# Gathers of the first rows in column parts, fills moved into the first two units, and another gate for the remainder chain

### What does this kernel compute?

```python
e = stack of eight table rows per sample                   # 1024 samples x 8 fields x 1024
x_not = e[:, not_idx]                                      # fields 2, 3
iv = e with e[:, not_idx] = tanh(relu(x_not @ Wn1 + bn1) @ Wn2 + bn2)
v = concat(iv[:, pairs[:, 0]], iv[:, pairs[:, 1]])         # and: (0,1), (2,3); or: (4,5)
and_out, or_out = relu(v @ W1 + b1) @ W2 + b2              # own weights for and, or
rem = sum over the fields in no pair of iv[:, f]           # here fields 6, 7
z = (and_out.sum + or_out.sum + rem) / count
y = three-layer tower on concat(z, dense_ctx)              # 1040 -> 512 -> 256 -> 1
```

### What does the change do?

The rows of the two nots' slots, each gathered whole before, are gathered in three parts: columns 0 to 255 of both slots, then 256 to 511 of both, then 512 to 1023 of both. Each part has its own semaphore and its own list of indices. The fills before unit 0 now cover only the first 256 columns; four others are spread over units 0 and 1, and the early weight splits move. The queue of weight loads waits for the first part of slot 0 ahead of unit 1, and for the second part of slot 1 ahead of unit 3. TensorE's first warm-up has 17 matmuls in place of 23. The broadcast that begins the chain into rem waits for 14 finished units in place of 16.

```diff
--- before.py
+++ after.py
@@ -20,14 +20,18 @@
 VOCAB = [1000, 12500, 12500, 1000, 1000, 1000, 1250, 1250]
 NOTS, ANDS, ORS = 2, 2, 1
 SLOTS = NOTS + 2 * ANDS + 2 * ORS
-L_NOT, L_PAIR, L_REST, LISTS = 0, NOTS, SLOTS, SLOTS + F
+
+NOT_PARTS = ((4, 0, 0), (4, 1, 2), (2, 1, 4))
+L_NOT, L_PAIR = 0, len(NOT_PARTS) * NOTS
+L_REST = L_PAIR + SLOTS - NOTS
+LISTS = L_REST + F
 SKIP = 1 << 20
 
 
 UCOL = 2 * COLS
 RAW, SPLIT = 8, 5
 LAST_PART = 3
-EARLY = {(0, 1): 1, (0, 3): 2, (1, 0): 3}
+EARLY = {(0, -1): 1, (0, 3): 2, (1, 3): 3}
 
 
 
@@ -77,7 +81,7 @@
 BIAS_LOADS = {10: (0, H), 24: (H, BIAS_COLS)}
 SMALL_LOADS_AT = 13
 ZROWS = 16
-WARM_UPS, WARM_BETWEEN, WARM_MORE = 23, 5, 2
+WARM_UPS, WARM_BETWEEN, WARM_MORE = 17, 5, 2
 DIN = DC + 1
 DSTACK = 2 * 32 + DIN
 D_ONES, D_W, D_BIAS, DCOLS = P, 2 * P, 2 * P + T1, 2 * P + T1 + T2
@@ -97,9 +101,9 @@
 
 WHOLE_FROM = 2
 FILLS = (
-    [Fill(-1, -1, "row", 0, 0, blocks=2), Fill(-1, -1, "row", 0, 2, blocks=2),
-     Fill(-1, -1, "row", 1, 0, blocks=1), Fill(-1, -1, "row", 1, 1, blocks=1),
-     Fill(0, 0, "row", 1, 2, blocks=2), Fill(0, 1, "row", 0, FB), Fill(0, 3, "row", 1, FB)]
+    [Fill(-1, -1, "row", 0, 0, blocks=2), Fill(-1, -1, "row", 1, 0, blocks=1), Fill(-1, -1, "row", 1, 1, blocks=1),
+     Fill(0, 2, "row", 0, 2, blocks=2), Fill(0, 3, "row", 1, 2, blocks=2),
+     Fill(1, 1, "row", 0, FB), Fill(1, 3, "row", 1, FB)]
     + [Fill(AT["n2", 1] + u, p, "field", s, 0) for u, p, s in ((1, 1, 2), (2, 0, 4), (2, 1, 5), (3, 0, 3))]
     + [Fill(AT["a1", 0] + u, p, "field", s, FB) for s, (u, p) in zip(FIRST + SECOND, ((2, 1), (2, 3), (4, 1), (4, 3)))]
     + [Fill(AT["a1", 0] + u, 1, "field", s, k) for u, s, k in ((6, 6, 0), (7, 6, FB), (8, 7, 0), (10, 7, FB))]
@@ -118,12 +122,12 @@
 
 PLACE_AT = [AT["n2", 1] - 1] * 4 + [AT["a1", 0] - 1] * 4 + [AT["a1", 0] + d for d in (1, 2, 3, 4)]
 SOURCES_AT = AT["n1", 1]
-PAIR_GATHERS_FROM, OR_GATHERS_FROM, REM_FROM = 3, AT["n2", 0] + 1, AT["a1", 0]
+PAIR_GATHERS_FROM, OR_GATHERS_FROM, REM_FROM = 3, AT["n2", 0] + 1, AT["n2", 1] + 2
 REM_AT = (AT["a1", 1] + 2, AT["a1", 1] + 4)
 PAIRS_AT = {AT["a1", 1] + 1: 0, AT["z", 0] - 1: 1}
 DENSE_AT = AT["n2", 1] + 1
 COUNT_AT = AT["n1", 1] + 2
-PAIR_ROWS_AT = (1, 0)
+PAIR_ROWS_AT = (1, 3)
 UNPAIRED_AT = AT["n1", 1]
 UNPAIRED_FROM = AT["n2", 0] + 4
 
@@ -235,6 +239,7 @@
         warm_ready = sem("warm_ready")
         setup = sem("setup")
         lists_ready, counted = sem("lists_ready"), sem("counted")
+        not_in = [[sem(f"not{s}_part{p}_in") for p in range(len(NOT_PARTS))] for s in range(NOTS)]
         row_in = [sem(f"row_in{s}") for s in range(SLOTS)]
         rem_set, rem_in = sem("rem_set"), sem("rem_in")
         src_ready = sem("src_ready")
@@ -285,8 +290,10 @@
             sp.dma_start(ident[:, :], ident_in).then_inc(ident_in_sem, 16)
 
 
-            sp.wait_ge(row_in[0], 16)
+            sp.wait_ge(not_in[0][0], 16)
             for u in range(1, RAW):
+                if u == 3:
+                    sp.wait_ge(not_in[1][1], 16)
                 load(u)
             for u in range(RAW, UNITS):
                 if u in BIAS_LOADS:
@@ -313,10 +320,15 @@
                     bounds_check=table.shape[0] - 1, oob_is_err=False, compute_op=op).then_inc(where, 16)
 
             pool.wait_ge(lists_ready, 1)
-            for s in range(NOTS):
-                gather(rows[:, s, :], tables, L_NOT + s, row_in[s])
-
-            pool.wait_ge(lists_ready, 2)
+            for p, (pieces, _, k0) in enumerate(NOT_PARTS):
+                if p == 1:
+                    pool.wait_ge(lists_ready, 2)
+                table = tables.rearrange("r (q c) -> (r q) c", q=pieces)
+                cols = slice(k0 * P, k0 * P + H // pieces)
+                for s in range(NOTS):
+                    gather(rows[:, s, cols], table, L_NOT + NOTS * p + s, not_in[s][p])
+
+            pool.wait_ge(lists_ready, 3)
             pool.wait_ge(unit_done, PAIR_GATHERS_FROM)
             for s in range(NOTS, X_HID[0]):
                 gather(rows[:, s, :], tables, L_PAIR + s - NOTS, row_in[s])
@@ -331,7 +343,7 @@
             pool.wait_ge(z_out, 16)
             pool.dma_start(rem[:, :], z_dram.to_broadcast([P, H])).then_inc(rem_set, 16)
 
-            pool.wait_ge(lists_ready, 3)
+            pool.wait_ge(lists_ready, 4)
             for f in range(F):
 
                 if f:
@@ -350,7 +362,8 @@
                 src = rows[:, f.slot, f.k0 * P:(f.k0 + f.blocks) * P]
                 if f.kind == "row":
 
-                    pe.wait_ge(row_in[f.slot], 16)
+                    part = max(p for p, (_, _, k0) in enumerate(NOT_PARTS) if k0 <= f.k0)
+                    pe.wait_ge(not_in[f.slot][part], 16)
                 elif f.kind == "field":
 
                     pe.wait_ge(placed, FIELD_FILLS.index(n) + 1)
@@ -624,7 +637,11 @@
 
                 steps[0] = 2 + NOTS
                 dve.wait_ge(setup, steps[0])
-                dve.tensor_copy(lists[:, L_NOT:L_NOT + NOTS], slot_row[:, 0:NOTS]).then_inc(lists_ready, 1)
+                for p, (pieces, first, _) in enumerate(NOT_PARTS):
+                    ins = dve.tensor_scalar(lists[:, L_NOT + NOTS * p:L_NOT + NOTS * (p + 1)], slot_row[:, 0:NOTS],
+                                            float(pieces), float(first), ALU.mult, ALU.add)
+                    if p != 1:
+                        ins.then_inc(lists_ready, 1)
 
             def pair_rows():
 
@@ -648,7 +665,7 @@
             def unpaired_rows():
 
 
-                dve.wait_ge(lists_ready, 2)
+                dve.wait_ge(lists_ready, 3)
                 add_up(tmp[:, :], is_fld[:, NOTS:SLOTS, :].rearrange("p s f -> p f s"), ALU.max)
                 ts(left[:, :], tmp[:, :], -1.0, 1.0, ALU.mult, ALU.add)
                 tt(tmp[:, :], is_fld[:, 0, :], is_fld[:, 1, :], ALU.max)
```

### What did one profiled run look like?

The page is one execution under the profiler, slowest core; times in us unless marked ns, Lnnn a source line. Parts: engine busy times, 40 slices in busy tenths (PEclk is TensorE's granted clock), DMA queues, the critical chain, the costliest instruction groups (busy, mean ns, idle before and its releaser), DMA issues.

```text
span 177.3 us, 2703 instructions; the slowest of 8 cores (169.5 to 177.3 us)
## 1 busy us (share of the span) xinstructions
PE 164.4 (93%) x1040; PEld 147.9 (83%) x1040; DVE 114.3 (64%) x146; ACT 105.1 (59%) x137; POOL 25.4 (14%) x22
## 2 busy tenths in 40 slices
PE   6959799999999999999999999999995399999984
PEld 5738799998888899999988888999995278888982
DVE  3213995845883984646649999947000899999730
ACT  2224776609659778566499787543435129878621
POOL 0400018202200100033035030404030000000000
PEclk9999999999999999999999999999999669999999
DMA  5599999999999999974546899999937079998000
GB/s 109 165 263 243 322 348 320 298 278 335 344 336 328 274 338 272 209 232 158 188 146 234 270 293 295 319 343 336 269 112 118 0 254 335 288 312 353 0 0 0
DMA packets 13128, 42.71 MB, mean 241 GB/s; under 512 B 2650, under 2 KB 2795, under 8 KB 13116
## 3 DMA queue, kind: packets, MB, share of 16 engines
q1 hardware_dynamic: 10636, 37.82, 65.8%
q0 software_dynamic: 2480, 4.73, 12.2%
HBM read 46.73 MB, written 0.00 MB: 264 GB/s over the span
## 4 chain that ended last, share of the span: by engine, by line
PE 86%; DMA 5%; issue 4%; DVE 2%; ACT 1%; POOL 1%; POOLq 0%; DVEq 0%
PE acc_ps L461 14%; PE acc_ps L462 14%; PE acc_ps L463 14%; PE acc_ps L389 13%; PE acc_ps L391 13%; PE acc_ps L390 13%; PE fill_ps L362 5%; DMA rows<-tables,lists 4%; DMA num_sb<-numbers 1%; DVE wsp L672 1%; POOL rows L310 1%; ACT wsp L484 1%; PE acc_ps L455 1%; ACT X L499 0%; DVE staged L757 0%
## 5 line engine op out<-in xcount | busy, mean ns | idle before, releaser
L672 DVE TENSOR_TENSOR wsp<-wraw,wsp 128x1024 fp32r<-128x1024 f32 x69 | 82.2, 1220 | 21.4 <-ACT wsp L484 20.4
L484 ACT ACTIVATE wsp<-wraw 128x1024 fp32r<-128x1024 f32 x69 | 71.9, 1058 | 39.5 <-PE acc_ps L391 19.1
L389 PE MATMUL acc_ps<-X,wsp 128*128 128x256 f32 x192 | 55.2, 288 | 1.2 <-DVE wsp L672 1.0
L391 PE MATMUL acc_ps<-X,wsp 128*128 128x256 f32 x192 | 54.4, 283 | 0.0
L390 PE MATMUL acc_ps<-X,wsp 128*128 128x256 f32 x192 | 54.3, 283 | 0.0
L461 PE MATMUL acc_ps<-wsp,X 128*128 128x512 f32 (+1 forms) x114 | 44.7, 392 | 5.0 <-issue 5.0
L462 PE MATMUL acc_ps<-wsp,X 128*128 128x512 f32 (+1 forms) x114 | 43.4, 381 | 0.0
L463 PE MATMUL acc_ps<-wsp,X 128*128 128x512 f32 (+1 forms) x114 | 43.3, 380 | 0.0
L389 PEld LDWEIGHTS acc_ps<-X,wsp 128*128 128x128 f32 x192 | 36.8, 192 | 2.0 <-DVE wsp L672 1.3
L390 PEld LDWEIGHTS acc_ps<-X,wsp 128*128 128x128 f32 x192 | 36.8, 192 | 0.1
L391 PEld LDWEIGHTS acc_ps<-X,wsp 128*128 128x128 f32 x192 | 36.8, 192 | 0.0
(11 more groups left out here) (71 smaller groups left out, 65.3 us busy)
## 6 DMA issues: line engine op xcount, KB each, us to landing
wraw<-units SPq DMA_DIRECT2D x69, 512.0 KB, 7.8
bias<-vectors SPq DMA_DIRECT2D x1, 640.0 KB, 13.7
bias<-vectors SPq DMA_DIRECT2D x1, 512.0 KB, 11.2
rem<-z_sum_dram POOLq DMA_DIRECT2D x1, 512.0 KB, 8.8
pair<-dense SPq DMA_DIRECT2D x1, 324.0 KB
rows<-tables,lists POOLq DMA_INDIRECT x8, 11.5
rem<-tables,lists POOLq DMA_INDIRECT x8, 6.6
ident<-ident_in SPq DMA_DIRECT2D x1, 72.0 KB, 4.2
```

The source lines that it names most:

```text
L389: pe.matmul(out, w[:, 0, :], x[:, :, 0, :], start=first, stop=False)
L391: mm = pe.matmul(out, w[:, 1, :], x[:, :, 0, :], start=False, stop=last)
L484: act.activation(wsp[:, u % SPLIT, 0, :], wraw[:, u % RAW, :], ACT.Copy).then_inc(w_hi, 1)
L672: dve.tensor_tensor(wsp[:, u % SPLIT, 1, :], wraw[:, u % RAW, :], wsp[:, u % SPLIT, 0, :].bitcast(f32), ALU.subtract).then_inc(w_split, 1)
```

### How fast was the old version?

| what | before |
|---|---|
| time, median of 3 runs | 180.61 us (179.34 to 190.89) |
| profiled execution, its own time | 179.12 us |
| its span, slowest core (core 0) | 177.3 us |
| spans of cores 0 to 7 | 177.3, 171.5, 172.5, 176.0, 169.5, 173.3, 174.1, 174.9 us |
| PE busy, share of the span | 164.4 us, 93% |
| core 0, 130 to 140 us: PE busy, granted clock, DMA share | 5.45 us, 0.92, 0.35 |
| core 0, 140 to 145 us: PE busy, granted clock | 4.60 us, 0.50 |
| longest wait of PE after the start, cores 3, 7, 1, 2 (for "issue") | 3.8, 4.4, 1.1, 0.3 us |
| wait of VectorE for the gathers into rem, cores 0 to 7 | 13.8, 9.9, 9.2, 12.7, 6.5, 7.4, 8.6, 13.2 us |
| first unit of weights, core 0 | issued at 1.20 us, read by ScalarE from 5.68 us |
| weight unit, median from issue to landing | 7.8 us |
| idle time of PE for row gathers, core 0 | 2.2 us in 2 waits |

### What happened to the run time?

Run time went up by 2.0%.

The changed kernel is slower: 184.13 us median (183.18 to 194.41, 5 runs) against 180.61 us (179.34 to 190.89, 5 runs); ratio 1.020, 95% interval 1.014 to 1.026, so the loss is clear and whether it exceeds 2% is not.

What follows compares the result with a forecast made beforehand. TensorE was taken as the bound from 19 to 135 us. From 180.6 us, 2.8 us at the start and 0.4 us in the chain into rem were subtracted, giving 177.4 us, with a range of 174.3 to 180.6.

Steps and rivals of the forecast that it cites:

- what unit 1 gains at its start reaches the end: TensorE, busy without a gap from 19 to 135 us, passes unit 1's 2.8 us gain on unless something awaits a transfer.
- Start of unit 0: With quarter rows landing 3 to 4 us after issue, unit 0 starts at about 11.5 us; first product before, 13.81.
- Start of unit 1: After its weights and a 2.3 us split, unit 1 starts at 16.2 us (14.8 to 18.1), gaining 2.8 us.
- the sum at the start: Estimate for units 0 and 1: starts at about 11.5 and 16.2 us, for a gain of 2.8 us.
- The halved stretch at 140 us: Core 0, after losing 5.0 us at 135 us, runs at a granted clock of 0.50 for some 5 us.
- the sentence on the other side: Six gathers' issue and backlogged transfers delay early units and remainder chain, giving 181.5 us; chance of within 2%: 0.53.
- The chain into the remainder: Broadcast gate opens two units earlier, but the bias-sum write lands at 65.7 us; chain gains about 0.4 us against TensorE.
- The stall of 5.0 us: Core 0's loss at 135 us; forecast to stay at about 4.6 us on the slowest core, moved ahead.

### Why was the prediction wrong?

The prediction was 177.4 us, 2 to 3 us faster; the kernel took 184.13 us, ratio 1.020 (1.014 to 1.026). The step that failed is the first one: that what unit 1 gains at its start reaches the end. The gain was spent before unit 3, and more with it.

**The main cause:** with the rows gathered in parts and the fills (transposes of gathered rows into the operand) moved between the first products, TensorE starts 1.6 to 3.1 us earlier and then stands idle for 2.8 to 4.9 us until unit 2 begins, where it was 1.0 us. On three of eight cores the clock was then halved for 6.8 us, worth 3.4 us each, and weights came late behind a held queue. The end of a core hangs on the chain of gathers into the remainder: it starts from a small bias sum, which stands in VectorE's program behind the weight splits around unit 13, and what follows the chain takes 38 to 40 us. The slowest core made its bias sum at 65.19 us where the slowest core of the kernel before made it at 58.99. The account of these 6.2 us, in us:

| slowest core, changed kernel against kernel before | us |
|---|---|
| first product, 10.67 for 13.81 | -3.1 |
| waits from there to the end of unit 3, 4.86 for 1.03 | +3.8 |
| halved clock from 17.1 to 23.9 us | +3.4 |
| from the end of unit 3 to the bias sum, 33.1 for 31.0 (ScalarE waited 7.2 us for weights there) | +2.1 |
| chain, 76.9 for 78.9 | -2.0 |
| from the end of the chain to the end, 39.9 for 39.4 | +0.5 |
| span, 181.95 for 177.29 | +4.7 |

Point by point:

- **Start of unit 0.** I said about 11.5 us; it was 10.6 to 11.0. Right, and a little better.
- **Start of unit 1.** I said 16.2 us, between 14.8 and 18.1, with the weights of unit 1 and their split as what it waits for; it was 15.8 to 18.3, against 17.9 to 20.6 before, and inside the range on seven cores. The forecast gain was 2.8 us, the measured one 0.1 to 4.8, 1.6 us on average. But on all eight cores the last release was the low part of the second fill of unit 0, 1.0 us after TensorE was ready, and not the weights. That the range held was luck.
- **"What unit 1 gains at its start reaches the end."** This step failed. Unit 1 now carries eight transposes, and unit 2 waits 1.50 us for the low part of the second fill: core 3, at full clock, started unit 1 at 15.85 us for 18.20, and ended unit 3 at 27.37 for 27.14. The prediction placed the fills nowhere; a fill that stands right before its first use costs the way through ScalarE and VectorE, 1.0 and 1.5 us here, on every core.
- **The clock** had no term in the sum at the start. The halved stretch at 140 us was in the rows I had; that new waits could make another was not considered. With idle matmuls on zeros put into the waits of units 0 to 2 of the changed kernel, and nothing else, no core of the profiled execution had a halved clock before 130 us, and the ratio to the kernel before fell from 1.020 to 0.993 (0.976 to 1.010, of two runs). With the weight queue not held, idle matmuls in the same waits took it from 1.027 (1.013 to 1.041) to 1.0045 (0.997 to 1.012), and the cores with a halved clock before 25 us from eight to one. In both pairs the intervals lie apart, in the second just so. The Trainium skill, page "TensorE: Matmul & The Clock Gate", section "HAM oscillation — how this bites in real kernels", tells of waits for transfers between short bursts of matmuls that send the array back to half rate; this trace agrees, though with shorter waits than in that section's example: the granted clock was 0.64 from 16 to 20 us, and it fell on core 1 at about 17.1 us, after waits of 1.64 and 0.70 us for rows. The three cores with a halved clock are those that had waited longest for rows since their first product, 1.8 to 2.3 us where the others had waited 0.3 to 1.5.
- **The held weight queue** was named only in the sentence on the other side, for 181.5 us (by its own terms 180.6 + 1 = 181.6); the mechanism was in play, the size too small. The queue waited 7.2 to 8.2 us for the second part of the rows on the four late cores and 5.7 to 7.0 us on the others, and the late ones had moved 3.1 to 3.3 MB by 20 us where the others had 3.9 to 4.2. With such a hold alone put into the kernel before, five of eight cores of the profiled execution made the bias sum 4 to 6 us late (two of them at full clock throughout), by way of ScalarE, which waited 14 us for weights on one of them, and its late copies. Taking the hold out of the changed kernel did not help either, 1.027: the rows then came later still, up to 3.7 us of wait for them at once. The Trainium skill, page "DMA: Bandwidth & Descriptors", section "Queues, rings and completion order", says that each DMA engine takes turns between its queues packet by packet; core 1's longest wait for rows rose from 1.6 to 3.6 us when the loads were let in beside them, which agrees.
- **The chain into the remainder.** I said the opened gate gives 0.4 us since the write of the bias sum holds the broadcast. The mechanism was right, the 0.4 us were not seen: with the gate moved alone the broadcast left at 66.2 us, as before, after 6.8 us of waiting for that write. The stall of 5.0 us was 4.5 and 5.2 us on the two slowest cores. What I did not see is that the chain carries any lateness at unit 13 to the end: on either kernel it took 71.5 to 79.1 us from the bias sum, and TensorE had no wait between 30 and 140 us on the two slowest cores. Core 1: 65.2 + 76.9 + 39.9 = 182 us.

What stays open is how the loss divides between waits, clock and late weights over all executions: the account above is of one execution. They lie one behind the other: with the clock kept full, four cores were as late at the bias sum (63.9 to 65.4 us) for want of weights. The two kernels with idle matmuls had ratios near 1, and their intervals are too wide to rank them or to set either apart from the kernel before. Also open is why the chain took from 66 to 80 us by core and run, and whether a bias sum made earlier in VectorE's program would free the end from all this; no run tried it.

### What carries over to other kernels?

Starting the busiest engine earlier is worth nothing if its next operands are not there, or if the end hangs on another chain: follow each of the first units to its last operand, and count a wait for every fill that stands right before its use. Smaller first transfers shorten the first wait and put the rest behind more issues and more competing loads; a hold that protects them is paid for later in weights. Before opening a gate, find what would hold next: here the write landed only 0.5 us before the gate opened, so opening it earlier changed nothing. Ask too what stands ahead of a small step that starts a long chain. On eight cores, look at every core, as the time is that of the one where two delays meet.

### What did the runs show of the hardware?

Gathers of 1 KB rows landed late beside weight loads: core 1's first parts took 3.0 us from issue to landing (4.39 to 7.37, where the weight queue was released), its second parts 7.5 and 8.0 us (7.11 to 14.6, 8.38 to 16.34) beside two weight loads, where whole 4 KB rows had taken 4.8 and 6.7 us in core 0 of the kernel before. GpSimd took 1.0 to 1.2 us for most of them, whatever the row's length. The last fill of unit 0 ran at 14.45 us on core 3 and at 16.47 us on core 1 of one execution, and which cores were late changed from kernel to kernel. The halved clock came in stretches of 3.4 or 6.8 us, once of 10.2 us, and 18 idle matmuls on zeros in the waits of three units kept it at full on all eight cores up to 130 us.
